# Attention stage of a fused transformer layer on eight cores: the rest of the QKV step (row norms, rotary embedding, its transposes) and the next tile's LayerNorm emitted behind the attention core instead of ahead of it

## Chip, cores and metric

One Trainium2 chip, all 8 cores, each with its own share of the sequence; nothing is exchanged between cores. The metric is the device time in microseconds (us) of the slowest core. Engines are named as in the profile: PE is TensorE's matmul stream, PEld its weight loads, DVE VectorE, ACT ScalarE, POOL GpSimd, SP SyncE; SPq, ACTq and POOLq are DMA issues of those engines.

## What is computed

One layer on x of shape 4 x 4096 x 1024, 16 heads of 64, attention limited to 128 positions on either side:

```
x = x + 0.5 * ffn(layernorm(x))
x = x + attn(layernorm(x))
x = x + 0.5 * ffn(layernorm(x))

attn: qkv = h @ Wqkv + b ; q, k = apply_rope(q), apply_rope(k)
      probs = softmax(q k^T / 8 + mask(|i-j| <= 128)) ; out = (probs v) @ Wo + bo
ffn:  xr, xk = mix of x and its row before with mu_r, mu_k
      r = sigmoid(xr Wr^T) ; k = relu(xk Wk^T)^2 ; out = r * (k Wv^T)
```

## The kernel before

Each core holds 20 tiles of 128 rows (a margin of 3 tiles ahead of its 16 and one behind). Three stages follow one another: the first FFN over all tiles (stage 1), attention (`emit_attn_stage`), the second FFN (stage 4). Tiles of x live in 8 slots of `xr_sb` and go to the DRAM scratch `xscr` between stages.

The program is written as five queues, one for each engine (`P.op("t"|"v"|"a"|"g"|"y", ...)` for PE, DVE, ACT, POOL and SP). An engine runs its queue strictly in the order of the calls; semaphores order the engines among themselves. So the place of a call in the Python text fixes its place in the engine's queue, and all instructions of one line of the loop below stand ahead of those of the next line on every engine that both use.

The attention stage runs over tiles j = 1 to 19. An iteration has these parts, in the kernel before in this order:

1. `emit_qkv(j)`: 6 blocks of 8 matmuls 128x512 plus one bias matmul (L600, L605) from `ln2fm` (LayerNorm output, features on partitions) into two PSUM banks, each evacuated by ACT (L624) to `qaug`, `kaug` or `vaug`. Then, in the same function, what is called the tail here: ACT squares q (L631), DVE sums it per head (L637) and clamps it (L642), ACT takes Ln and Exp (L644, L646), DVE multiplies (L650), DVE applies the rotary embedding to q and to k in six passes of 128x1024 (L662, L667, L672), and SP transposes q and k with DMAs (`qaug` to `qpl`, `kaug` to `kpl`).
2. `emit_ln2(j + 1)`: LayerNorm of the next tile: two ACT passes (L204, L207), four small DVE operations (L211 to L218), ACT Ln and Exp (L227, L228), one DVE pass (L234), and an SP transpose into `ln2fm`, for which the next `emit_qkv` waits.
3. `emit_attn_core(j - 2)`: for each of 16 heads three score matmuls (L704), ACT exp (L713), DVE gate (L718), three value matmuls two heads later (L731), and the result copied out by ACT (L741, even heads) or DVE (L746, odd heads). Then DVE divides by the row sums (L755, L759, 16 times L762) and SP transposes into `attnfm`. It needs the transposed q and k of tiles up to j - 1, so nothing of the tail of tile j.
4. `emit_wo(j - 3)`: 2 blocks of 8 matmuls 128x512 plus bias (L784, L789), each added by DVE to `xr_sb` (L795); then POOL writes the tile to `xscr`.
5. At j = 6 only: POOL issues three DMAs that cast the FFN weights from float32 to float16 in DRAM (`ffn16`). POOL issues them behind the write of tile 3, and they wait for the output projection of that tile.
6. `load_x(j + 5)`: POOL loads a further tile.

The core runs for j = 4 to 19 and the output projection for j = 5 to 19. Behind the loop ACT issues three loads of 2 MB that put the FFN weights into `warena`, and then come `emit_attn_core(18)`, `emit_wo(17)` and `emit_wo(18)`. `emit_attn_core(18)` is the only core that needs the tail of tile 19.

Of the kernel before, what the change touches and what calls it, by code (L numbers as in the profile page):

```python
# [18 lines left out]
QT0, QT1 = 2, 18  # L19
# [47 lines left out]
def build_nc():  # L67
# [53 lines left out]
    qsq_free = {0: []}  # L121
    qsq_waw = []
# [20 lines left out]
    for hf, snw in ((0, "gw0a"), (1, "gw0b")):  # L143
        P.op("g", GD(warena[:, :, 512 * hf:512 * (hf + 1)],
                     AP(wr_d.tensor, 512 * hf, [[DM, 128], [128 * DM, 8], [1, 512]])),
             incs=[(snw, 16)])
# [5 lines left out]
    for nmw, (i, wd) in (("gw1", (1, wk_d)), ("gw2", (2, wv_d))):  # L152
# [5 lines left out]
         incs=[("gwo", 16)])  # L158
    g_wo = ("gwo", P.n("gwo"))
    for o, i in ((gates_sb[:, :, :], gates_d), (mu_sb[:, :], mu_d), (bsel_sb[:, :], bsel_d)):  # L160
# [5 lines left out]
         waits=[a_misc], incs=[("v", 1)])  # L166
    for par in range(2):
        P.op("v", lambda v, par=par: v.tensor_tensor(S_sb[:, par, :], S_sb[:, par, :],
                                                     pm1_sb[:, :], ALU.mult),
             waits=[g_misc], incs=[("v", 1)])  # L170
    P.op("v", lambda v: v.tensor_scalar(Cq_sb[:, :, :], C_sb[:, :, :], 0.125, None, ALU.mult),
         waits=[g_misc], incs=[("v", 1)])
# [4 lines left out]
         waits=[g_misc, ("v", P.n("v"))], incs=[("s", 1)])  # L177
# [3 lines left out]
         waits=[("s", P.n("s"))], incs=[("v", 1)])  # L181
# [3 lines left out]
         waits=[("v", P.n("v"))], incs=[("s", 1)])  # L185
    P.op("a", lambda a: a.activation(kb2s[:, NH:2 * NH], kb2s[:, NH:2 * NH], AF.Exp, scale=0.5),
         waits=[("s", P.n("s"))], incs=[("s", 1)])
    with nc.allow_low_precision(reason="stabilizer scale; any nearby value is valid"):
        P.op("v", lambda v: v.tensor_scalar(kb2row[:, :], kb2s[:, NH:2 * NH], 14.2, -1.0,
                                            ALU.add, ALU.mult),  # L190
             waits=[("s", P.n("s"))], incs=[("v", 1)])
    P.op("t", lambda t: t.matmul(pb[7][:, 0:NH], ones1[0:1, :], kb2row[0:1, :],
                                 start=True, stop=True),
         waits=[("v", P.n("v"))], incs=[("t", 1)])
    P.op("v", lambda v: v.tensor_copy(nkb2b[:, :], pb[7][:, 0:NH]),
         waits=[("t", P.n("t"))], incs=[("v", 1)])
# [308 lines left out]
    def emit_attn_stage(barrier, t_s1_mm, t_s1, s1_slots, s1_spill):  # L505
        s2 = ExitStack()
        lsb = lambda n, s, d: s2.enter_context(nc.sbuf_tensor(n + "_s2", s, d))
        qaug = lsb("qaug", [128, 2 * DM], F16)
        kaug = lsb("kaug", [128, 2 * DM], F16)
# [14 lines left out]
             waits=list(barrier), incs=[("v", 1)])  # L524
        P.op("v", lambda v: v.memset(AP(kaug, 65, [[2 * DM, 128], [128, NH], [1, 63]]), 0.0),
             incs=[("v", 1)])
        P.op("v", lambda v: v.memset(AP(qaug, 65, [[2 * DM, 128], [128, NH], [1, 63]]), 0.0),
             incs=[("v", 1)])
        for sl in range(4):
            P.op("v", lambda v, sl=sl: v.memset(  # L530
                AP(vaug, sl * NH * 65 + 64, [[4 * NH * 65, 128], [65, NH], [1, 1]]), 1.0),
                incs=[("v", 1)])
# [12 lines left out]
        attnun_free = {0: []}  # L545
        tr_tok = {}
        v_evac = {}
        wo_spill = {}
        ln2_tok = {}
        norm_tok = {}  # L550
# [5 lines left out]
        def load_x(tl):  # L556
            sn = f"gl{tl % 8}"
            w = [slot_free[tl % 8]] if tl % 8 in slot_free else list(barrier)
            if P.n(sn) > 0:
                w.append((sn, P.n(sn)))  # L560
            P.op("g", GD(xr_sb[:, tl % 8, :], xscr[tl * 128:(tl + 1) * 128, :]),
                 waits=w, incs=[(sn, 16)])
            xtok[tl] = (sn, P.n(sn))
# [4 lines left out]
        for part, wkey in ((0, "r"), (1, "k"), (2, "v")):  # L568
# [5 lines left out]
                 waits=[("t", t_s1.get(wkey, t_s1_mm)), g_qkv16], incs=[(snq, 16)])  # L574
# [4 lines left out]
        def emit_ln2(j):  # L579
            par = j % 2  # L580
            sn = f"yl{par}"
            lt = emit_ln(xr_sb[:, j % 8, :], par, [xtok[j]])
            ln2_tok[j] = lt
            P.op("y", YT(ln2fm[:, par, :, :], ln_tm[:, par, :]),
                 waits=[("v", lt)] + ln2fm_free[par] +
                       ([(sn, P.n(sn))] if P.n(sn) > 0 else []),
                 incs=[(sn, 16)])
            lnT_free[par] = [(sn, P.n(sn))]
            y_ln2[j] = (sn, P.n(sn))

        def emit_qkv(j):
# [3 lines left out]
            ev = []  # L595
            for js in range(6):
                bk = js % 2
                for c in range(8):
# [5 lines left out]
                        waits=wm)  # L604
# [14 lines left out]
                else:  # L619
# [5 lines left out]
                     waits=w, incs=[("s", 1)])  # L625
# [2 lines left out]
            ln2fm_free[par] = [("t", toks[-1])]  # L628
            t_qkv_last[0] = toks[-1]
            v_evac[j] = ev[5]  # L630
            P.op("a", lambda a: a.activation(qsq[:, :],  # L631
                                             AP(qaug, 0, [[2 * DM, 128], [128, NH], [1, 64]]),
                                             AF.Square),
                 waits=[("s", ev[1])] + qsq_free[0] + qsq_waw[:], incs=[("s", 1)])
            qsq_waw[:] = [("s", P.n("s"))]
            s_sq = P.n("s")
            P.op("v", lambda v: v.tensor_reduce(qm[:, 0, :],  # L637
# [2 lines left out]
                 waits=[("s", s_sq)], incs=[("v", 1)])  # L640
# [4 lines left out]
                 waits=[("v", P.n("v"))], incs=[("s", 1)])  # L645
            P.op("a", lambda a: a.activation(qm[:, 1, :], qm[:, 1, :], AF.Exp, scale=0.5),  # L646
                 waits=[("s", P.n("s"))], incs=[("s", 1)])
            s_nrm = P.n("s")
            with nc.allow_low_precision(reason="stabilizer M col; any nearby value is valid"):
# [3 lines left out]
                    waits=[("s", s_nrm), ("v", v_pre)], incs=[("v", 1)])  # L653
            m_tok = P.n("v")
            par2 = (j + 1) % 2
            rope_tok = {}
            for which, aug, evw in (("q", qaug, ev[1]), ("k", kaug, ev[3])):
                CC = Cq_sb if which == "q" else C_sb
                SS = Sq_sb if which == "q" else S_sb
                dv = AP(aug, 0, [[2 * DM, 128], [128, NH], [1, 64]])  # L660
                sv = AP(aug, 32, [[2 * DM, 128], [128, NH], [-32, 2], [1, 32]])
                P.op("v", lambda v, dv=dv, par2=par2, CC=CC: v.tensor_tensor(  # L662
                    t1[:, :].rearrange("p (h d) -> p h d", h=NH), dv, CC[:, par2, :]
                    .rearrange("p (h d) -> p h d", h=NH), ALU.mult),
                    waits=[("s", evw)] + ([("v", v_cq)] if which == "q" else []),
                    fence=(which == "k"), incs=[("v", 1)])
                P.op("v", lambda v, sv=sv, par2=par2, SS=SS: v.tensor_tensor(  # L667
                    t2[:, :].rearrange("p (h b d) -> p h b d", h=NH, b=2), sv,
                    SS[:, par2, :].rearrange("p (h b d) -> p h b d", h=NH, b=2), ALU.mult),
                    incs=[("v", 1)])  # L670
                w = [("s", s_sq)] if which == "q" else []
                P.op("v", lambda v, dv=dv: v.tensor_tensor(  # L672
                    dv, t1[:, :].rearrange("p (h d) -> p h d", h=NH),
                    t2[:, :].rearrange("p (h d) -> p h d", h=NH), ALU.add),
                    waits=w, fence=True, incs=[("v", 1)])
                rope_tok[which] = P.n("v")
            sn = f"yt{j % 4}"
            P.op("y", YT(qpl[:, j % 4, :, :], qaug[:, :]),
                 waits=[("v", rope_tok["q"]), ("v", m_tok)] + qpl_free[j % 4] +
                       ([(sn, P.n(sn))] if P.n(sn) > 0 else []),  # L680
                 incs=[(sn, 16)])
            P.op("y", YT(kpl[:, j % 4, :, :], kaug[:, :]),
                 waits=[("v", rope_tok["k"])] + kpl_free[j % 4], incs=[(sn, 16)])
# [130 lines left out]
        emit_ln2(1)  # L814
        for j in range(1, NT):
            emit_qkv(j)
            if j + 1 < NT:
                emit_ln2(j + 1)
            if j == 1 or j == 19:
                slot_free[j % 8] = ("v", ln2_tok[j])  # L820
            if QT0 <= j - 2 <= QT1:
                emit_attn_core(j - 2)
            if QT0 <= j - 3 <= QT1:
                emit_wo(j - 3)
            if j == 6:
                for ii, wd in enumerate((wr_d, wk_d, wv_d)):
                    P.op("g", GD(ffn16[:, ii * DM:(ii + 1) * DM], wd),
                         waits=([("t", P.n("t"))] if ii == 0 else []), incs=[("gf6", 16)])
                g_ffn16[0] = P.n("gf6")
            if j + 5 < NT:  # L830
                load_x(j + 5)
        g_w4 = []
        for sn4, i in (("aw4r", 0), ("aw4k", 1), ("aw4v", 2)):
            P.op("a", AD(warena[:, :, i * DM:(i + 1) * DM],
                         ffn16[:, i * DM:(i + 1) * DM].rearrange("(c p) d -> p c d", p=128)),
                 waits=([("t", t_qkv_last[0]), ("gf6", g_ffn16[0])] if i == 0 else []),
                 incs=[(sn4, 16)])
# [12 lines left out]
         incs=[("gq6", 16)])  # L850
# [3 lines left out]
    if STAGES > 1:  # L854
        bar1 = mkbar()
        g_w4, s23_slots, s23_spill = emit_attn_stage(bar1, t_s1_mm, s1_lastW, s1_slots, s1_spill)
        if STAGES > 3:
            bar2 = mkbar()
            emit_ffn_stage(4, barrier=bar2, g_w=g_w4, slot_init=s23_slots, spill_prev=s23_spill)
# [108 lines left out]
```

How the kernel before makes its waits and increments, by code:

```python
    def replay(self, q, eng, sems):  # L55
        for waits, build, incs in self.qs[q]:
            for s, v in waits:
                eng.wait_ge(sems[s], v)
            inst = build(eng)
            for s, a, _ in incs:
                if inst is None:
                    eng.sem_inc(sems[s], a)
                else:
                    inst.then_inc(sems[s], a)
```

## Time and profile before

| what | value |
|---|---|
| three runs, median (lowest, highest) | 1599.52 us (1599.45, 1602.04) |
| profiled execution | 1598.26 us |
| its span, slowest core (core 6) | 1596.7 us |
| spans of the 8 cores | 1581.7 to 1596.7 us |
| granted TensorE clock, mean | 0.773 to 0.775 |
| busy share PE, PEld, DVE, ACT, POOL | 60%, 26%, 38%, 31%, 2% |
| chain that ended last | PE 38%, DVE 20%, DMA 13%, issue 10%, ACT 8% |

The span is the time from the first to the last instruction of a core; the profiled execution's own time has 1.6 us more around it. Busy shares are averages over stages with different limits: the FFN stages take about 0 to 450 us and 1290 to 1597 us, the attention stage about 467 to 1290 us. The granted clock is TensorE's, as a share of 2.4 GHz; 0.50 means 1.2 GHz. Times of a timeline row are in us from the span's start.

### The profile page before, as it was taken

Reading aid. Unit: us, or ns where it says so; the run is one execution under the profiler, and the core shown is the slowest. Engines: PE = TensorE matmul, PEld = TensorE weight load, DVE = VectorE, ACT = ScalarE, POOL = GpSimd, SP = SyncE. Lnnn points to the kernel's source line nnn. Section 1 sums busy time; section 2 is a strip of 40 time slices with the busy share of each in tenths; the row PEclk is TensorE's granted clock in tenths of the full one; section 3 lists DMA queues with packets and bytes.
Section 4 is the critical chain, followed back from the end, with each engine's and each line's share of the span. In section 5 each row is a group of like instructions: output and inputs, shape, how many; then the busy total and the mean of one; then the engine's idle time right before and its main releaser. Section 6 shows DMA issues by size and latency. Waiting matters only on the chain.

```text
span 1596.7 us, 18625 instructions; the slowest of 8 cores (1581.7 to 1596.7 us)
## 1 busy us (share of the span) xinstructions
PE 951.8 (60%) x4645; PEld 415.9 (26%) x4645; DVE 613.9 (38%) x1674; ACT 497.0 (31%) x1054; POOL 38.4 (2%) x71
## 2 busy tenths in 40 slices
PE   0066740776715637663576777777777626776676
PEld 0022310332301213332233333333333302332222
DVE  1065402444421134442234443333444525445542
ACT  0133320234102234331333333333343413432321
POOL 1000000000010000000000000000000010000000
PEclk9999875889866776775677777777777667888788
DMA  9914496331283122259332223223222661332322
GB/s 154 212 34 96 103 116 105 96 105 54 85 253 83 33 51 55 58 77 138 85 67 67 58 61 61 54 67 54 54 53 54 162 207 47 93 92 80 85 61 67
DMA packets 224373, 141.16 MB, mean 88 GB/s; under 512 B 195472, under 2 KB 197648, under 8 KB 224080
## 3 DMA queue, kind: packets, MB, share of 16 engines
q1 hardware_dynamic: 193088, 48.25, 16.6%
q0 software_dynamic: 16592, 50.08, 15.8%
q10 hardware_dynamic: 14592, 41.63, 7.7%
q8 instruction: 45, 0.74, 0.2%
q14 instruction: 56, 0.46, 0.1%
HBM read 86.47 MB, written 39.85 MB: 79 GB/s over the span
## 4 chain that ended last, share of the span: by engine, by line
PE 38%; DVE 20%; DMA 13%; issue 10%; ACT 8%; SPq 4%; another core or an unknown queue 3%; ACTq 2%; DVEq 1%; POOL 0%; POOLq 0%
PE pb L600 14%; PE pb L401 6%; PE pb L784 5%; PE pb L704 5%; DMA ln_fm_s<-ln_tm 4%; SPq L137 4%; DVE xkm_s L346 4%; PE pb L731 3%; DVE xrm_s L341 3%; DMA kfm_s<-kpre_s 3%; PE pb L605 2%; ACT qsq L207 2%; PE pb L369 2%; DMA ln2fm_s<-ln_tm 2%
## 5 line engine op out<-in xcount | busy, mean ns | idle before, releaser
L600 PE MATMUL pb<-warena,ln2fm_s 128*128 128x512 f16 x912 | 228.5, 396 | 109.3 <-DMA ln2fm_s<-ln_tm 109.3
L401 PE MATMUL pb<-warena,kfm_s 128*128 128x512 f16 x560 | 159.3, 449 | 170.8 <-DMA kfm_s<-kpre_s 170.8
L704 PE MATMUL pb<-qpl_s,kpl_s 65*128 65x128 f16 x816 | 121.7, 286 | 165.0 <-ACT probsT_s L713 162.8
L369 PE MATMUL pb<-warena,xrm_s 128*128 128x512 f16 x560 | 137.0, 401 | 125.0 <-DVE stats L211 51.6
L637 DVE TENSOR_REDUCE qm_s<-qsq 128x16 f32<-128x1024 f16 x19 | 23.2, 1220 | 333.3 <-ACT qsq L631 333.3
L713 ACT ACTIVATE probsT_s<-pb 128x384 bf16<-128x384 f32 x272 | 131.2, 490 | 53.0 <-PE pb L704 47.5
L600 PEld LDWEIGHTS pb<-warena,ln2fm_s 128*128 128x128 f16 x912 | 82.3, 100 | 224.6 <-issue 149.2
L401 PEld LDWEIGHTS pb<-warena,kfm_s 128*128 128x128 f16 x560 | 61.5, 112 | 265.6 <-issue 222.3
L369 PE MATMUL pb<-warena,xkm_s 128*128 128x512 f16 x560 | 126.6, 379 | 0.0
L379 ACT ACTIVATE r_sb_s<-pb 128x512 f16<-128x512 f32 x70 | 38.9, 595 | 277.9 <-DVE xr_sb L414 137.4
L204 ACT ACTIVATE ln_tm<-xr_sb 128x1024 f16<-128x1024 f32 x56 | 58.9, 1052 | 185.6 <-issue 63.9
L718 DVE TENSOR_TENSOR probsT_s<-probsT_s,gates_sb 128x256 bf16<-128x256 bf16 x272 | 77.9, 291 | 93.8 <-ACT probsT_s L713 67.3
L704 PEld LDWEIGHTS pb<-qpl_s,kpl_s 65*128 65x128 f16 x816 | 63.1, 116 | 186.7 <-issue 175.7
L369 PEld LDWEIGHTS pb<-warena,xrm_s 128*128 128x128 f16 x560 | 56.1, 102 | 202.1 <-issue 145.8
L731 PE MATMUL pb<-vaug_s,probsT_s 128*128 128x65 f16 x816 | 90.0, 235 | 24.9 <-DVE probsT_s L718 9.8
L624 ACT ACTIVATE qaug_s<-pb 128x512 f16<-128x512 f32 x38 | 22.7, 597 | 237.3 <-PE pb L605 237.3
L784 PE MATMUL pb<-warena,attnfm_s 128*128 128x512 f16 x272 | 90.9, 495 | 2.3 <-DMA attnfm_s<-attn_tm_s 1.9
L336 DVE TENSOR_TENSOR d_fm_s<-ln_fm_s 128x2048 f16<-128x2048 f16 x18 | 22.2, 1234 | 145.3 <-DMA ln_fm_s<-ln_tm 137.4
L731 PEld LDWEIGHTS pb<-vaug_s,probsT_s 128*128 128x128 bf16 x816 | 55.6, 116 | 68.0 <-issue 64.6
L369 PEld LDWEIGHTS pb<-warena,xkm_s 128*128 128x128 f16 x560 | 54.8, 98 | 66.0
L409 DVE SCALAR_TENSOR_TENSOR t_sb_s<-pb,r_sb_s 128x512 f32<-128x512 f32 x70 | 47.0, 687 | 52.8 <-PE pb L401 52.8
L234 DVE TENSOR_SCALAR ln_tm<-xr_sb,stats 128x1024 f16<-128x1024 f32 x56 | 43.9, 811 | 48.8 <-ACT stats L228 48.8
(82 smaller groups left out, 843.2 us busy)
## 6 DMA issues: line engine op xcount, KB each, us to landing
xr_sb<-xscr POOLq DMA_DIRECT2D x36, 512.0 KB, 4.5
xr_sb<-x ACTq DMA_DIRECT2D x20, 512.0 KB, 6.6
xscr<-xr_sb ACTq DMA_DIRECT2D x19, 512.0 KB, 3.3
xscr<-xr_sb POOLq DMA_DIRECT2D x17, 512.0 KB, 2.9
out<-xr_sb ACTq DMA_DIRECT2D x16, 512.0 KB, 2.6
wqkv<-wqkv POOLq DMA_DIRECT2D x1, 6144.0 KB, 63.2
warena<-wqkv ACTq DMA_DIRECT2D x3, 2048.0 KB, 29.8
warena<-ffn ACTq DMA_DIRECT2D x3, 2048.0 KB, 20.4
```

The costliest lines, as they stand in the source:

```text
L137: YT = lambda o, i: (lambda y: y.dma_start(o, i, transpose=True))
L204: P.op("a", lambda a: a.activation(ln_tm[:, par, :], x_ap, AF.Copy, accum_out=sl(0)), waits=list(waits) + lnT_free[par] + stats_free.pop(s ...
L341: P.op("v", lambda v, c=c, gp=gp, o=o: v.scalar_tensor_tensor(xrm2[:, gp, c, o:o + 256], d_fm[:, c, o:o + 256], negmu[:, c:c + 1], ln_fm[: ...
L346: P.op("v", lambda v, c=c, gp=gp, o=o: v.scalar_tensor_tensor(xkm2[:, gp, c, o:o + 256], d_fm[:, c, o:o + 256], negmu[:, 8 + c:9 + c], ln_ ...
L369: t.matmul(pb[bk][:, :], xm[:, gp, c, 128 * ti:128 * (ti + 1)], warena[:, c, woff + 512 * js:woff + 512 * (js + 1)], start=(c == 0), stop= ...
L401: P.op("t", lambda t, bk=bk, c=c, pp=pp, js=js: t.matmul(pb[bk][:, :], kfm[:, pp, c, :], warena[:, c, 2 * DM + 512 * js:2 * DM + 512 * (js ...
L600: P.op("t", lambda t, bk=bk, c=c, par=par, js=js: t.matmul(pb[bk][:, :], ln2fm[:, par, c, :], warena[:, c, 512 * js:512 * (js + 1)], start ...
L704: P.op("t", lambda t, sl=sl, h=h, ci=ci, par=par, bk=bk_sc: t.matmul(pb[bk][:, ci * 128:(ci + 1) * 128], AP(kpl, sl * NH * 128 + h * 128, ...
L713: P.op("a", lambda a, h=h, bk=bk_sc, hp=hp: a.activation(probsT[:, hp, :], pb[bk][:, 0:384], AF.Exp), waits=[("t", sc_tok[(i, h)])] + wp, ...
L718: P.op("v", lambda v, hp=hp, gi=gi: v.tensor_tensor(AP(probsT, hp * 384, [[4 * 384, 128], [256, 2], [1, 128]]), AP(probsT, hp * 384, [[4 * ...
L731: P.op("t", lambda t, sl=sl, h=h, ci=ci, hp=hp, bk=bk_pv: t.matmul(pb[bk][:, 0:65], AP(probsT, hp * 384 + ci * 128, [[4 * 384, 128], [1, 1 ...
L784: P.op("t", lambda t, bk=bk, c=c, par=par, js=js: t.matmul(pb[bk][:, :], attnfm[:, par, c, :], warena[:, c, 3 * DM + 512 * js:3 * DM + 512 ...
```

## The change

The tail is cut out of `emit_qkv` into a function of its own, `emit_qkv_tail`, and the loop calls the attention core ahead of it. The order on every queue becomes QKV matmuls and evacuations of j, core j - 2, tail of j, LayerNorm of j + 1, output projection j - 3. No instruction is added, removed or altered, and no wait either.

```diff
+        qkv_ev = {}
...
             v_evac[j] = ev[5]
+            qkv_ev[j] = (ev[1], ev[3])
+
+        def emit_qkv_tail(j):
+            ev1, ev3 = qkv_ev[j]
             P.op("a", lambda a: a.activation(qsq[:, :],
                                              AP(qaug, 0, [[2 * DM, 128], [128, NH], [1, 64]]),
                                              AF.Square),
-                 waits=[("s", ev[1])] + qsq_free[0] + qsq_waw[:], incs=[("s", 1)])
+                 waits=[("s", ev1)] + qsq_free[0] + qsq_waw[:], incs=[("s", 1)])
...
-            for which, aug, evw in (("q", qaug, ev[1]), ("k", kaug, ev[3])):
+            for which, aug, evw in (("q", qaug, ev1), ("k", kaug, ev3)):
...
         for j in range(1, NT):
             emit_qkv(j)
+            if QT0 <= j - 2 <= QT1:
+                emit_attn_core(j - 2)
+            emit_qkv_tail(j)
             if j + 1 < NT:
                 emit_ln2(j + 1)
             if j == 1 or j == 19:
                 slot_free[j % 8] = ("v", ln2_tok[j])
-            if QT0 <= j - 2 <= QT1:
-                emit_attn_core(j - 2)
             if QT0 <= j - 3 <= QT1:
                 emit_wo(j - 3)
```

## Rows read from the trace of the kernel before

All rows are of core 6, the slowest.

**Rows 1.** Waits between 653 and 1237 us: total us, times, longest.

```profile
PE pb L704 <- ACT probsT_s L713: 136.9, 21, 10.6
```

**Rows 2.** Timeline of iteration 9: start, us, engine, line, operation, [idle before <- releaser].

```profile
809.48 1.90 PE L600 MATMUL pb<-warena,ln2fm_s 128*128 128x512 f16 x8
...
822.38 0.51 PE L704 MATMUL pb<-qpl_s,kpl_s 65*128 65x128 f16 x6
...
823.15 1.05 ACT L631 ACTIVATE qsq<-qaug_s 128x1024 f16<-128x1024 f16 x1
824.30 1.22 DVE L637 TENSOR_REDUCE qm_s<-qsq 128x16 f32<-128x1024 f16 x1 [13.88 <-ACT qsq L631]
...
826.20 0.22 ACT L646 ACTIVATE qm_s<-qm_s 128x16 f32<-128x16 f32 x1
...
831.17 2.44 SPq L137 DMA_TRANSPOSE kpl_s<-kaug_s  x1
...
832.43 0.87 ACT L713 ACTIVATE probsT_s<-pb 128x384 bf16<-128x384 f32 x2
832.66 0.81 DVE L234 TENSOR_SCALAR ln_tm<-xr_sb,stats 128x1024 f16<-128x1024 f32 x1 [0.77 <-ACT stats L228]
...
844.77 0.33 PE L731 MATMUL pb<-vaug_s,probsT_s 128*128 128x65 f16 x3 [0.58 <-DVE attn_un_s L746]
...
846.18 2.69 DVE L762 TENSOR_SCALAR attn_tm_s<-attn_un_s,zs_s 128x64 f16<-128x64 f32 x16
...
849.27 0.69 DVE L795 TENSOR_TENSOR xr_sb<-pb,xr_sb 128x512 f32<-128x512 f32 x1 [0.40 <-PE pb L789]
...
851.18 1.90 PE L600 MATMUL pb<-warena,ln2fm_s 128*128 128x512 f16 x8
```

**Rows 3.** Timeline of iterations 3 and 4, DVE and PE rows.

```profile
560.20 1.22 DVE L637 TENSOR_REDUCE qm_s<-qsq 128x16 f32<-128x1024 f16 x1 [21.11 <-ACT qsq L631]
...
572.91 3.29 PE L600 MATMUL pb<-warena,ln2fm_s 128*128 128x512 f16 x8 [14.50 <-DMA ln2fm_s<-ln_tm]
...
578.60 1.90 PE L600 MATMUL pb<-warena,ln2fm_s 128*128 128x512 f16 x8
```

**Rows 4.** Busy time by stretch; the third number from the end is TensorE's granted clock.

```profile
826.00:828.00 2.00, 0.00 (x0) 0.00 (x0) 1.42 (x3) 1.91 (x5) 0.00 (x0) 0.50 0.00 0
...
1268.00:1269.00 1.00, 0.94 (x10) 0.52 (x9) 0.48 (x3) 0.91 (x3) 0.00 (x0) 0.84 1.06 383
```

**Rows 5.** Timeline, first exp and last value matmuls of `emit_attn_core(18)`.

```profile
1263.97 0.87 ACT L713 ACTIVATE probsT_s<-pb 128x384 bf16<-128x384 f32 x2 [7.62 <-PE pb L704]
...
1275.43 0.33 PE L731 MATMUL pb<-vaug_s,probsT_s 128*128 128x65 f16 x3 [0.49 <-DVE attn_un_s L746]
```

**Rows 6.** Timeline of PE, first QKV matmuls of iterations 5 and 19.

```profile
609.51 3.57 PE L600 MATMUL pb<-warena,ln2fm_s 128*128 128x512 f16 x8
...
1223.78 1.90 PE L600 MATMUL pb<-warena,ln2fm_s 128*128 128x512 f16 x8
```

**Rows 7.** Timeline around the weight cast, iterations 6 to 8.

```profile
696.29 0.54 POOL L135 DMA_DIRECT2D xscr<-xr_sb  x1 [37.58 <-DVE xr_sb L795]
...
735.58 23.26 SPq L137 DMA_TRANSPOSE kpl_s<-kaug_s  x1
...
764.61 3.57 PE L600 MATMUL pb<-warena,ln2fm_s 128*128 128x512 f16 x8 [28.72 <-DMA ln2fm_s<-ln_tm]
...
771.62 1.90 PE L600 MATMUL pb<-warena,ln2fm_s 128*128 128x512 f16 x8
```

**Rows 8.** Timeline of the attention stage's end, ACTq and PE.

```profile
1256.24 5.78 ACTq L136 DMA_DIRECT2D warena<-ffn  x3
...
1288.12 0.38 PE L789 MATMUL pb<-wob_sb,ones 1*128 1x512 f16 x1
```

**Rows 9.** Issue to landing of the three weight loads (min, median, max us).

```profile
DMA to landing us min/median/max: 10.4/20.4/25.2
```

**Rows 10.** Chain that ended last, its piece at 1260 us: start, us, what.

```profile
1260.70 16.60 DMA attnfm_s<-attn_tm_s
```

## Prediction

> **What bounds the kernel now.** I read three views. First the waits of the attention stage: in it PE's largest wait that a compute engine ends is that of the score matmuls for ACT's exp, 136.9 us in 21 waits, 10.6 us the longest [rows 1]. Once an iteration PE is held up for ten microseconds. Then one iteration in order of time [rows 2], in which everything repeats every 41.70 us (809.48 to 851.18):
>
> - QKV matmuls 809.48 to 822.38: 12.90 us, or 2.15 for each of the six blocks.
> - 822.38 to 832.43: 10.05 us. PE has issued the first two heads' scores and can do no more, since ACT takes the first exp only behind the tail and the next tile's LayerNorm. This is the gap that the change removes.
> - The core, from the first exp at 832.43 to the end of the last value matmuls at 845.10: 12.67 us.
> - The output projection, 845.10 to 851.18: 6.08 us, with the next QKV right behind it. PE waits for nothing there, because `ln2fm` had been ready since before the core.
>
> So PE's order sets the end, and the tail and LayerNorm are on that path once. Third, the busy time by stretch: in the gap TensorE's granted clock falls to 0.50, its 1.2 GHz level [rows 4]; I come back to it.
>
> **What the change moves.** No instruction is added or taken out, so the sum is one of positions.
>
> *The gap ahead of the core goes.* ACT starts the square at 823.15, so from then it could start the exp: 0.77 us after the QKV matmuls instead of 10.05. That is 9.28 us off.
>
> *The core is a little quicker.* One core in this trace follows dense matmuls directly, as all will: `emit_attn_core(18)`, 1263.97 to 1275.76 or 11.79 us, 0.88 less than 12.67 [rows 5]. Its clock stayed full for the first five microseconds and fell in the slice 1268 to 1269 (mean 0.84) [rows 4].
>
> *The gap comes back ahead of the next QKV.* The tail and the LayerNorm are now behind the core, and QKV(j + 1) needs the LayerNorm. Behind the last value matmuls at 845.10, DVE first has the core's normalisation in its queue, up to 848.87: 3.77 us. Then comes the tail's reduce. ACT's square is done by then and saves nothing, for ACT's next step waits for DVE. From reduce to the next QKV matmuls, where PE waits for just this, it is 560.20 to 572.91: 12.71 us [rows 3]. With 0.10 us between two DVE instructions the distance from the core's end to the next QKV is 3.77 + 0.10 + 12.71 = 16.58 us. The output projection, emitted behind it but free on PE, covers 6.08 of these; it is all the cover there is. PE idles about 10.5 us, no less than it did before. What DVE has behind the LayerNorm are the two residual adds of 0.69 us (849.27 is one of them); POOL's write of the tile and its next load wait for them, and both have four iterations of slack.
>
> *The QKV matmuls then start at half clock.* Today they follow the projection, which takes the slow start on itself. Where QKV starts out of a long gap, its first two blocks last 5.69 us (572.91 to 578.60) [rows 3] to 7.01 us (764.61 to 771.62) [rows 7] instead of 4.30: 1.39 to 2.71 us more, I take 2.05. The projection that now takes the slow part ahead of the gap gives nothing back, as it is in the shadow. The Trainium skill (TensorE: Matmul & The Clock Gate, Why this matters for your kernels) advises against idle gaps between matmul bursts, since the clock drops to half in them; the 0.50 of rows 4 agrees, and it speaks against this change, which puts the gap ahead of the larger burst. By that page the loss would be what I take from the rows.
>
> An iteration becomes 12.90 + 2.05 + 0.77 + 11.79 + 16.58 = **44.09 us**.
>
> **The sum, by stretches.**
>
> - Iterations 9 to 18 (809.48 to 1223.78): 414.30 us become 440.9: +26.6.
> - Iteration 4 has no projection, so before it had no wait behind its core at all: 572.91 to 609.51 is 36.60 us. It becomes 44.09 with its own slow start of 1.39 in place of 2.05, 43.43: +6.8.
> - Iterations 5 to 7 hold the weight cast. From 609.51 to POOL's write of tile 3 at 696.29 it is 86.78 us [rows 6, 7]. From there the cast fills the DMA engines: a transpose's issue takes 23.26 us instead of 2.44, and QKV(8) starts 68.3 us after the write, at 764.61, after a wait of 28.72. In the changed kernel that write stands behind the residual adds, so behind the LayerNorm's DVE pass: 9.17 (833.47 less 824.30) + 2 x 0.69 + about 0.5 for POOL = 11.1 us from the reduce, 1.6 ahead of QKV(7). `ln2fm` for tile 7 is then in flight already and escapes the cast. Up to the write it is 2 x 44.09 - 1.6 = 86.6, no change. The transposes of tile 7 come later in the cast, when it is nearly over; QKV(8) can't start before they are through: 68.3 us or up to 3 more. I take +1.5, rounded for the whole to +1.3.
> - Iteration 8: 44.87 to 44.09: -0.8.
> - The end, QKV(19) to the last projection matmul: 1223.78 to 1288.50, 64.7 us. Here the tail of tile 19 loses its cover: core 18 needs it, and core 17 no longer stands between. To the end of core 17 it is 27.5 us (12.90 + 2.05 + 0.77 + 11.79). Without any contention k's transpose has landed after at most 16.58 more (the LayerNorm's goes behind it on SP). Then 0.5 to the exp, 12.67 for a core from a cold clock, and 3.77 (normalisation) + 3.54 (DVE's end to PE's start, 12.71 - 9.17) + 4.30 (projection): 68.9, or +4.2. But ACT issues the three weight loads right behind the tail's Exp (826.42, 2.12 us behind the reduce), so 6.0 us behind core 17, ahead of both transposes. Before, they were issued at 1256.24, when q and k of tile 19 had long landed, and the last landed 25.2 us after its issue [rows 8, 9]; a transpose of half the size issued into them took 16.60 us to land [rows 10]. If k lands 16.6 after its issue (3.87 + 6.87 behind core 17), the end is +15; if both wait for the last load (6.0 + 25.2 + 2.44 + 3.5 = 37.1 instead of 16.58), +24.8. I take +20, between these and nearer neither.
>
> Sum: 26.6 + 6.8 + 1.3 - 0.8 + 20 = +53.9 us. On the profiled execution's 1598.26 us that gives 1652.2; the median of the runs is 1.3 us higher, so **1653 us**. The FFN stages aren't touched and shift as they are.
>
> The Trainium skill (Trainium Kernel Development and Optimization, Key Constraints) says that DMAs from SP, ACT and POOL run on the same 16 engines and interleave. The 23.26 us transpose agrees that they aren't independent; pure interleaving at the end would put it nearer +15.
>
> **Rivals.**
>
> 1. *The end is not contended.* The q transpose is issued within three microseconds of the first load and might get ahead of most of it. For it: a 256 KB transpose landed in 16.60 us while 6 MB took 25. Against it: those 16.60 us are two thirds of the loads' own time, for half the bytes of either transpose that counts here. The end costs +4, the total is 1637.
> 2. *The cast catches the LayerNorm of tile 7.* The margin is only 1.6 us plus the cast's own start. If `ln2fm` is delayed to the cast's end, QKV(7) starts 68.3 us after the write instead of 1.6 before it was due, so some 67 more, and iteration 7 falls from about 68 to 44: +43, or 1696 us. It decides once the write of tile 3 is issued some 3 us ahead of where I put it.
> 3. *The clock stays full.* The projection is dense and stands right before the gap, and the core starts at full clock. If the clock lasted through core and gap, QKV would save its 2.05 and the core another 0.9, and an iteration would be 41.1: ten of them -2.9, iteration 4 +4.5, 5 to 7 -4.6, iteration 8 -3.7, end between +0.3 and +16. That is 1593 to 1609 us, and this is the side on which the kernel would be faster. Against it: the clock fell inside core 18 and in every gap of ten microseconds [rows 4]. It decides only if no gap lowers the clock; saving the slow start alone leaves an iteration at 42.0, still above 41.4.
> 4. *The order changes nothing that counts*, since PE's idle time only moves: break-even needs 2.7 us less in each iteration. Time 1599. Slow start and normalisation, 2.05 + 3.77, are the terms that speak against it.
>
> **How the numbers follow.** Forecast 0.65, rival 1 0.18, rival 2 0.08, rival 3 0.05 (0.02 faster, the rest slower), rival 4 0.02 (same), and 0.02 for an unforeseen stall that makes it slower still. The slow start's bounds (1.39 and 2.71) move the sum by 10 us either way and the end's by 5, so the forecast's own range is 1641 to 1668. With rival 1 and a little contention of the tile's write with `ln2fm` (0.5 us in 15 gaps) the range is 1631 to 1677. Within 0.2%, 3 us, a measurement can't tell it from no change. Slower 0.95, same 0.03, faster 0.02.
>
> **What the changed profile would show.** Right: exp starts 0.8 us behind QKV; PE waits 10 us for `ln2fm` once an iteration, some 15 times; the first QKV block takes 3.6 us at clock 0.50; iterations of 44 us; transposes of tile 19 landing 20 us or more after issue and core 18 late. Wrong: QKV blocks of 1.90 us behind the gap (rival 3), core 18 within 17 us of core 17's end (rival 1), or a gap of over 50 us ahead of QKV(7) (rival 2).

## The result and the profile after

The changed kernel is slower: 1663.02 us median of nine runs (1657.7 to 1679.92) against 1601.83 of ten (1599.45 to 1618.56), a ratio of 1.0404 with a 95% interval of 1.0368 to 1.044. Its profiled execution took 1660.81 us with a slowest core of 1659.3 us; the forecast was 1653 us (1631 to 1677). I read core 6 again (span 1659.1 us), so that its rows stand against [rows 1 to 10] core by core. Line numbers are one higher in `emit_qkv` (L600 is now L601) and five higher from the tail on (L631 is L636, L784 is L789); each run below has line numbers of its own.

PE's waits between 653 and 1262 us (total us, times, longest) are the counterpart of [rows 1]:

```profile
PE pb L601 <- DMA ln2fm_s<-ln_tm: 162.9, 13, 36.5
...
PE pb L709 <- ACT probsT_s L718: 13.7, 13, 1.3
```

The waits for ACT's exp fall from 136.9 to 13.7 us in all, and a wait for the transposed LayerNorm, which from iteration 5 on had occurred only in the cast before, takes their place: some 10.5 us in each iteration, and 36.5 in the cast. Iteration 9 in order of time, the counterpart of [rows 2]:

```profile
817.37 3.57 PE L601 MATMUL pb<-warena,ln2fm_s 128*128 128x512 f16 x8 [10.05 <-DMA ln2fm_s<-ln_tm]
821.41 2.40 PE L601 MATMUL pb<-warena,ln2fm_s 128*128 128x512 f16 x8
824.06 1.90 PE L601 MATMUL pb<-warena,ln2fm_s 128*128 128x512 f16 x8
...
833.43 0.87 ACT L718 ACTIVATE probsT_s<-pb 128x384 bf16<-128x384 f32 x2
...
845.04 0.33 PE L736 MATMUL pb<-vaug_s,probsT_s 128*128 128x65 f16 x3 [0.40 <-DVE attn_un_s L751]
...
845.41 3.57 PE L789 MATMUL pb<-warena,attnfm_s 128*128 128x512 f16 x8
...
846.44 2.69 DVE L767 TENSOR_SCALAR attn_tm_s<-attn_un_s,zs_s 128x64 f16<-128x64 f32 x16
849.05 1.21 DVE L642 TENSOR_REDUCE qm_s<-qsq 128x16 f32<-128x1024 f16 x1
...
858.40 1.56 SPq L137 DMA_TRANSPOSE ln2fm_s<-ln_tm  x1
860.02 0.54 POOL L135 DMA_DIRECT2D xscr<-xr_sb  x1 [40.35 <-DVE xr_sb L800]
...
861.89 3.57 PE L601 MATMUL pb<-warena,ln2fm_s 128*128 128x512 f16 x8 [10.08 <-DMA ln2fm_s<-ln_tm]
```

QKV begins at half clock (3.57 us for eight matmuls, then 2.40, then 1.90), the exp comes 0.77 us behind QKV's end at 832.66, and from the last value matmuls (845.37) it is 16.52 us to the next QKV. The reader can see why in three rows: DVE's normalisation (846.44), the tail's reduce behind it (849.05), and the LayerNorm's transpose at 858.40, for which QKV waits. In the gap and behind it the granted clock (third number from the end) is 1.2 GHz:

```profile
858.00:861.00 3.00, 0.00 (x0) 0.00 (x0) 1.42 (x3) 0.00 (x0) 0.54 (x1) 0.50 1.16 229
862.00:865.00 3.00, 3.00 (x8) 0.91 (x6) 0.00 (x0) 0.00 (x0) 0.53 (x1) 0.50 0.21 78
```

The end, the counterpart of [rows 8, 10] (timeline of SP, ACT and PE):

```profile
1298.56 11.16 SPq L137 DMA_TRANSPOSE qpl_s<-qaug_s  x1
1309.88 10.68 SPq L137 DMA_TRANSPOSE kpl_s<-kaug_s  x1
```
```profile
1295.81 6.52 ACTq L136 DMA_DIRECT2D warena<-ffn  x3
```
```profile
1324.33 0.80 PE L709 MATMUL pb<-qpl_s,kpl_s 65*128 65x128 f16 x6 [28.18 <-DMA kpl_s<-kaug_s]
```

The weight loads go out 2.75 us ahead of q's transpose, both transposes take about 11 us to issue instead of about 2, and PE stands for 28.18 us ahead of core 18. The chain that ended last shows how that wait is made up (start, us, what): k's transpose stands behind the issue of q's on SP and then lands in 14.00 us.

```profile
1298.56 11.16 SPq L137
1309.88 14.00 DMA kpl_s<-kaug_s
1323.88 0.45 issue
```

The cast, the counterpart of [rows 7] (POOL, SP and PE):

```profile
700.48 0.54 POOL L135 DMA_DIRECT2D xscr<-xr_sb  x1 [40.01 <-DVE xr_sb L800]
```
```profile
738.64 24.86 SPq L137 DMA_TRANSPOSE qpl_s<-qaug_s  x1
763.65 3.46 SPq L137 DMA_TRANSPOSE kpl_s<-kaug_s  x1
767.31 1.23 SPq L137 DMA_TRANSPOSE ln2fm_s<-ln_tm  x1
```
```profile
772.74 3.57 PE L601 MATMUL pb<-warena,ln2fm_s 128*128 128x512 f16 x8 [36.54 <-DMA ln2fm_s<-ln_tm]
```

Stretch by stretch, core 6 of either trace:

| stretch | before | after | difference | forecast |
|---|---|---|---|---|
| to QKV(4) | 572.91 | 570.36 | -2.6 | 0 |
| iteration 4 | 36.60 | 43.42 | +6.8 | +6.8 |
| iterations 5 to 7, cast | 155.10 | 158.96 | +3.9 | +1.3 |
| iteration 8 | 44.87 | 44.63 | -0.2 | -0.8 |
| iterations 9 to 18 | 414.30 | 445.40 | +31.1 | +26.6 |
| QKV(19) to last projection | 64.72 | 86.08 | +21.4 | +20 |
| from there to stage 4's first matmul | 39.2 | 40.8 | +1.6 | 0 |
| rest | 269.0 | 269.4 | +0.4 | 0 |
| sum | | | +62.4 | +53.9 |

### The profile page after: what moved, and what is told of

Same layout as the page of the kernel before. It is cut to its first block, busy times and chain, and to the rows that moved or that the text cites. A ratio compares the mean times of both kernels' runs of the same rounds, so it can differ in the third digit from the quotient of the medians.

```text
span 1659.3 us, 18625 instructions; the slowest of 8 cores (1650.6 to 1659.3 us)
## 1 busy us (share of the span) xinstructions
PE 983.7 (59%) x4645; PEld 416.8 (25%) x4645; DVE 612.9 (37%) x1674; ACT 496.2 (30%) x1054; POOL 38.4 (2%) x71
## 4 chain that ended last, share of the span: by engine, by line
PE 36%; DVE 22%; DMA 15%; issue 9%; ACT 7%; SPq 5%; another core or an unknown queue 3%; ACTq 2%; DVEq 1%; POOL 0%; POOLq 0%
PE pb L601 15%; PE pb L401 6%; PE pb L709 6%; SPq L137 4%; DMA ln2fm_s<-ln_tm 4%; PE pb L736 4%; DMA ln_fm_s<-ln_tm 4%; DVE xkm_s L346 3%; PE pb L369 3%; DVE xrm_s L341 3%; DMA kfm_s<-kpre_s 3%; DVE attn_tm_s L767 3%; PE pb L606 2%; ACT qsq L207 2%
## 5 line engine op out<-in xcount | busy, mean ns | idle before, releaser
L601 PE MATMUL pb<-warena,ln2fm_s 128*128 128x512 f16 x912 | 249.7, 423 | 271.0 <-DMA ln2fm_s<-ln_tm 271.0
L401 PE MATMUL pb<-warena,kfm_s 128*128 128x512 f16 x560 | 163.0, 457 | 164.9 <-DMA kfm_s<-kpre_s 164.9
L369 PE MATMUL pb<-warena,xrm_s 128*128 128x512 f16 x560 | 141.0, 410 | 125.8 <-DVE stats L211 51.3
L601 PEld LDWEIGHTS pb<-warena,ln2fm_s 128*128 128x128 f16 x912 | 86.5, 105 | 400.9 <-issue 334.9
L709 PE MATMUL pb<-qpl_s,kpl_s 65*128 65x128 f16 x816 | 117.6, 278 | 46.7 <-DMA kpl_s<-kaug_s 27.2
L736 PE MATMUL pb<-vaug_s,probsT_s 128*128 128x65 f16 x816 | 86.6, 229 | 16.9 <-DVE attn_un_s L751 6.6
L789 PE MATMUL pb<-warena,attnfm_s 128*128 128x512 f16 x272 | 91.7, 498 | 1.0 <-DMA attnfm_s<-attn_tm_s 0.5
L736 PEld LDWEIGHTS pb<-vaug_s,probsT_s 128*128 128x128 bf16 x816 | 52.1, 112 | 63.3 <-issue 59.1
L341 DVE SCALAR_TENSOR_TENSOR xrm_s<-d_fm_s,negmu,ln_fm_s 128x256 f16<-128x256 f16 x144 | 58.6, 479 | 2.1
```

Source lines behind the costliest of these rows:

```text
L341: P.op("v", lambda v, c=c, gp=gp, o=o: v.scalar_tensor_tensor(xrm2[:, gp, c, o:o + 256], d_fm[:, c, o:o + 256], negmu[:, c:c + 1], ln_fm[: ...
L369: t.matmul(pb[bk][:, :], xm[:, gp, c, 128 * ti:128 * (ti + 1)], warena[:, c, woff + 512 * js:woff + 512 * (js + 1)], start=(c == 0), stop= ...
L401: P.op("t", lambda t, bk=bk, c=c, pp=pp, js=js: t.matmul(pb[bk][:, :], kfm[:, pp, c, :], warena[:, c, 2 * DM + 512 * js:2 * DM + 512 * (js ...
L601: P.op("t", lambda t, bk=bk, c=c, par=par, js=js: t.matmul(pb[bk][:, :], ln2fm[:, par, c, :], warena[:, c, 512 * js:512 * (js + 1)], start ...
L709: P.op("t", lambda t, sl=sl, h=h, ci=ci, par=par, bk=bk_sc: t.matmul(pb[bk][:, ci * 128:(ci + 1) * 128], AP(kpl, sl * NH * 128 + h * 128, ...
L736: P.op("t", lambda t, sl=sl, h=h, ci=ci, hp=hp, bk=bk_pv: t.matmul(pb[bk][:, 0:65], AP(probsT, hp * 384 + ci * 128, [[4 * 384, 128], [1, 1 ...
```

## Experiments

Ratios are to the kernel before, run on the same chip, each with its 95% interval; the changed kernel stands at 1.0404. All core traces are of that kernel's slowest core unless said otherwise.

**1. Weight loads that wait (e1_loads_wait).**

```diff
-            P.op("a", AD(warena[:, :, i * DM:(i + 1) * DM],
+            P.op("g", GD(warena[:, :, i * DM:(i + 1) * DM],
...
-                 waits=([("t", t_qkv_last[0]), ("gf6", g_ffn16[0])] if i == 0 else []),
+                 waits=([("t", t_qkv_last[0]), ("gf6", g_ffn16[0]), tr_tok[19]] if i == 0 else []),
```

> The changed kernel with one edit: the three loads of the FFN weights behind the loop are issued by POOL and wait for the transposes of tile 19, so that these run on free DMA engines. Theory (the end pays mostly for the contention of transposes with the loads): PE's wait for k ahead of core 18 falls from 27.2 us to about 10.6, both transposes are issued in 2 to 2.5 us instead of 10 to 11, the transpose of core 18's output now falls into the loads and gives back up to 5 us; total some 11 us (8 to 17) below the changed kernel, ratio to the kernel before about 1.033. Rival (the end pays for the lost cover alone, the chain behind core 17 being that long): the wait stays at 25 us or more and the time within 3 us of the changed kernel.

Measured: ratio 1.0275 (1.0238 to 1.0313). Timeline of core 3, SP and PE:

```profile
1301.32 1.99 SPq L137 DMA_TRANSPOSE qpl_s<-qaug_s  x1
1303.46 3.23 SPq L137 DMA_TRANSPOSE kpl_s<-kaug_s  x1
```
```profile
1309.35 0.80 PE L709 MATMUL pb<-qpl_s,kpl_s 65*128 65x128 f16 x6 [10.44 <-DMA kpl_s<-kaug_s]
...
1332.91 2.73 PE L789 MATMUL pb<-warena,attnfm_s 128*128 128x512 f16 x8 [4.09 <-DMA attnfm_s<-attn_tm_s]
```

The wait falls from 26.8 us (core 3 of the changed kernel) to 10.44, a new wait of 4.09 us appears at the last projection, whose transpose now falls into the loads, and QKV(19) to the last projection matmul takes 73.3 us instead of 84.7: 11.4 less, as expected. The runs' ratio gives some 20 us less; the intervals leave 9 to 32. So 16 of the 27 us of that wait came with the loads, and 10 are the uncovered chain itself. The edit changes both the engine that issues the loads and the time when they go out; the two were not taken apart.

**2 and 3. Matmuls in the gap (e2_warm, e2b_warm_longer).**

```diff
+            if 4 <= j < NT - 1:
+                for di in range(34):
+                    P.op("t", lambda t, j=j, di=di: t.matmul(
+                        pb[2][:, :], ln2fm[:, j % 2, di % 8, :],
+                        warena[:, di % 8, 0:512], start=True, stop=True),
+                        waits=(bank_free[2] if di == 0 else []))
+                P.op("t", lambda t, j=j: t.matmul(
+                    pb[2][:, :], ln2fm[:, j % 2, 0, :], warena[:, 0, 0:512],
+                    start=True, stop=True), incs=[("t", 1)])
```

That is 35 matmuls; the second run has `range(45)`, so 46.

> The changed kernel with 35 more 128x512 matmuls per iteration (j = 4 to 18) behind the output projection, into a PSUM bank that is free then, results unused: they fill the gap ahead of the next QKV and nothing else. Theory (QKV pays 2.05 to 2.3 us an iteration for starting at half clock): the first QKV block lasts 2.15 us instead of 3.6 to 4.1, iterations of 42.2 us instead of 44.5, 14 of them give some 30 us back, total about 1630, ratio 1.02. Rival (the slow start is hidden by something else, or more TensorE work lowers the clock elsewhere): no more than 8 us back.

> As the run with 35 extra matmuls in the gap, but with 46, since those ended 2.4 to 3.5 us ahead of the QKV matmuls and in most iterations the clock had fallen by then; where it had not, the iteration took some 42 us. Theory (QKV's start at half clock costs 2.05 to 2.4 us an iteration): now nearly every first QKV block is issued within 2.2 us, iterations of 42.1 us, about 1632 us in all, ratio 1.019. Rival: the iterations stay at 44.

Measured: 1.0322 (1.0291 to 1.0352), then 1.0222 (1.0204 to 1.0239). The first was half a miss: outside iterations 5 and 8 the filling left PE idle for 2.6 to 3.8 us ahead of QKV, and in all of these but one the first block was slow, wholly or in part. Its trace has both outcomes side by side (first rows of QKV(10), whose first eight matmuls took 1.89 us, and of QKV(11), 3.56 us):

```profile
860.86 1.46 PE L601 MATMUL pb<-warena,ln2fm_s 128*128 128x512 f16 x6 [2.57 <-DMA ln2fm_s<-ln_tm]
903.26 2.28 PE L601 MATMUL pb<-warena,ln2fm_s 128*128 128x512 f16 x5 [3.16 <-DMA ln2fm_s<-ln_tm]
```

With 46 matmuls every QKV but the two behind the longest waits (4.17 us in iteration 5, 27.48 in the cast) starts at full clock, here QKV(10):

```profile
860.14 1.89 PE L601 MATMUL pb<-warena,ln2fm_s 128*128 128x512 f16 x8 [0.81 <-DMA ln2fm_s<-ln_tm]
```

Core ends at 801.28 and 1226.43 us, ten iterations apart, give 42.5 us each against 44.5. That is the slow start, isolated: 2.0 us an iteration, and by the ratios some 29 us in all (21 to 38 by the intervals). The distance from core to QKV stays as it was (16.9 us on average against 16.8), so the filling hides nothing else.

**4. Normalisation behind the LayerNorm (e3_norm_late).**

```diff
+            if QT0 <= j - 2 <= QT1:
+                emit_norm(j - 2)
             if QT0 <= j - 3 <= QT1:
                 emit_wo(j - 3)
```

`emit_norm` holds L760 to L767 of the changed kernel and the transpose behind them, taken out of the core.

> The changed kernel with the core's normalisation (two small DVE operations, 16 of 128x64, and the transpose behind them) emitted behind the LayerNorm of tile j + 1 instead of ahead of the tail; all else alike. Theory (DVE's 3.77 us of normalisation lie on the path from the core to the next QKV): the gap from the last value matmuls to the next QKV goes from 16.5 to 12.8 us, in 14 iterations and at the end, -55 us, about 1606, ratio 1.003. Rival (another wait, ACT's or the transposes', takes its place): less than 20 us back.

Measured: 1.0138 (1.0103 to 1.0174), 43 us below the changed kernel where 55 were expected. Timeline of core 7:

```profile
886.09 1.06 ACT L637 ACTIVATE qsq<-qaug_s 128x1024 f16<-128x1024 f16 x1
...
886.21 0.33 PE L737 MATMUL pb<-vaug_s,probsT_s 128*128 128x65 f16 x3 [0.42 <-DVE attn_un_s L752]
...
887.24 1.22 DVE L643 TENSOR_REDUCE qm_s<-qsq 128x16 f32<-128x1024 f16 x1 [0.37 <-ACT qsq L637]
```

Here ACT's square ends after the core, and the reduce waits for it: it starts 0.70 us behind the last value matmuls, which the normalisation had covered. In iterations 9 to 18 the distance from core to QKV averages 14.4 us instead of 16.8, 2.4 of the 3.8 us. The square explains 0.7 of the rest. Another 0.5 stands on the LayerNorm's transpose, by the same means: it is issued 0.2 us later behind DVE's pass, and QKV starts 0.4 us later behind the issue (3.83 against 3.46). Why it does, no run shows.

**5. LayerNorm ahead of the core, tail behind it (e4_ln_ahead).**

```diff
             emit_qkv(j)
+            if j + 1 < NT:
+                emit_ln2(j + 1)
             if QT0 <= j - 2 <= QT1:
                 emit_attn_core(j - 2)
             emit_qkv_tail(j)
-            if j + 1 < NT:
-                emit_ln2(j + 1)
```

> Order QKV(j), LayerNorm(j+1), core(j-2), tail(j), projection(j-3): of what was moved only the tail stays behind the core. Theory: no PE wait for the LayerNorm ahead of QKV; a gap of about 4.5 us ahead of the core; and a new wait, since the evacuation of q of the next tile must wait until k of this tile is transposed (single qaug and kaug), some 15.5 us behind the core, so that PE stops about 5.5 us behind the second QKV block. 12.9 + 4.7 + 12.2 + 6.1 + 5.7 = 41.6 us an iteration, like the kernel before, and the end still contended: about 1620, ratio 1.01. Rival (the tail is free behind the core, as the core of its own iteration doesn't need it): iterations of 36 us, about 1535.

Measured: 1.0287 (1.0256 to 1.0318); iterations take 44.3 us, 2.7 more than expected. The rival fell, and the new wait is there as forecast, 5.87 us (SP, ACT and PE rows of core 3):

```profile
848.88 2.00 SPq L137 DMA_TRANSPOSE kpl_s<-kaug_s  x1
853.76 1.08 ACT L625 ACTIVATE qaug_s<-pb 128x512 f16<-128x512 f32 x2 [9.63 <-DMA kpl_s<-kaug_s]
854.50 1.86 PE L601 MATMUL pb<-warena,ln2fm_s 128*128 128x512 f16 x4 [5.87 <-ACT qaug_s L625]
```

What my sum had left out is what follows that wait: the third block starts at half clock, 3.57 us instead of 1.90, and with the next block that is 2.2 us more. A gap is paid twice where QKV's matmuls stand behind it, in the middle of QKV as well as ahead of it.

**6 and 7. LayerNorm ahead of QKV (e5_ln_before_qkv, e6_ln_before_core_before).** Both move `emit_ln2(j + 1)` to the head of the loop; the first keeps the order tail, core of the kernel before, the second the changed order core, tail.

> The order of the kernel before (tail ahead of the core), but LayerNorm(j+1) emitted ahead of QKV(j), so that ACT and DVE do it under matmuls. Theory (the gap of the kernel before is the chain of both, and the LayerNorm is the part that need not lie there): exp of head 0 starts some 4 us behind QKV instead of 10, but the gates wait for DVE's rotary passes until 8.7 us behind QKV; gap and core together 19 instead of 22.7 us, iterations of 38 us, no contention at the end; about 1535 us, ratio 0.96. Rival (ACT's evacuations of QKV wait behind the LayerNorm's Ln and Exp and hold PE back by as much): 1580 or more.

> The changed order with LayerNorm(j+1) ahead of QKV(j): order LayerNorm(j+1), QKV(j), core(j-2), tail(j), projection. Theory: no PE wait for the LayerNorm at all; what remains of the change is the wait of q's evacuation for k's transpose (single buffers), 5.9 us behind the second QKV block, with a restart at half clock of 2.2 us: 12.9 + 5.9 + 2.2 + 12.7 + 6.1 = 39.8 us an iteration, the end contended as in the changed kernel; about 1588 us, ratio 0.99. Rival (a 15 us chain behind the core stays on the path in another guise): iterations of 44 us, 1640.

Measured: 0.9668 (0.9651 to 0.9685) and 0.9887 (0.9862 to 0.9911). Iterations 9 to 18 average 39.2 us and 39.9 us, the latter worked out between 775.80 and 1174.70. In the first, exp of head 0 stands 3.96 us behind QKV (874.63 against 870.67). In the second PE's waits between 653 and 1180 us have no LayerNorm left; the evacuation of q has taken over:

```profile
PE pb L601 <- ACT qaug_s L625: 97.6, 12, 35.4
```

So the changed order is worth something once the LayerNorm is out of the way (39.9, with QKV taking 6 to 9 us longer than its 12.97 for waits and slow starts), but the old order with the same relief is faster: by 0.7 us an iteration, and most of all at the end, where core 18 waits 28.52 us for k in the second run and not at all for k in the first.

**8. Two buffers for q and k (e7_two_buffers).** `qaug` and `kaug` twice, the evacuation waiting for the transposes of tile j - 2; the tables `Cq_sb` and `Sq_sb` make room and exp gets `scale=0.125`; what these two do by themselves was not measured.

> The run before this one with two buffers each for q and k ahead of the transposes (qaug, kaug); to make room the scaled rotary tables are dropped and the factor 1/8 goes into exp's scale. Theory (then nothing of the tail is waited for by PE in its own iteration): 12.9 + 12.7 + 6.1 = 31.8 us an iteration, PE never idle between QKV, core and projection; the cast and the end remain as they were; about 1450 us, ratio 0.905. Rival (DVE or the transpose queue becomes the bound): iterations of 36 us or more, 1510.

Measured: 0.9412 (0.9379 to 0.9444). This time the rival held: iterations of 36.5 us. Waits of core 5, 757 to 1122 us:

```profile
ACT stats L219 <- DVE stats L210: 46.0, 10, 4.6
...
PE pb L596 <- ACT qaugb_s L620: 16.1, 5, 3.8
PE pb L596 <- ACT qaug_s L620: 14.5, 5, 3.2
```

ACT stands 4.6 us in the LayerNorm's Ln until DVE has been through normalisation, tail and residual adds, and the evacuation of QKV stands behind it. The bound is the order on ACT, not DVE's work: with the same work in another order the next run takes 32.0 us an iteration.

**9 and 10. LayerNorm two tiles ahead, and the bulk DMAs moved (e8_ln_two_ahead, e9_loads_and_cast).**

```diff
+        emit_ln2(2)
         for j in range(1, NT):
-            if j + 1 < NT:
-                emit_ln2(j + 1)
             emit_qkv(j)
             if QT0 <= j - 2 <= QT1:
                 emit_attn_core(j - 2)
+            if j + 2 < NT:
+                emit_ln2(j + 2)
             emit_qkv_tail(j)
...
-            if j == 6:
+            if j in (6, 9, 12):
```

The last two lines are of the second run alone: one weight is cast at each of the three iterations. Its weight loads at the end are those of experiment 1.

> The run with two buffers (qaug, kaug), with LayerNorm(j+2) emitted between core(j-2) and tail(j) instead of LayerNorm(j+1) ahead of QKV(j). In the run before, ACT's evacuation of the first QKV block stood behind the LayerNorm's Ln, which waits until DVE has done normalisation, tail and residual adds; PE stopped 3 us and restarted at half clock. Theory: that wait goes, iterations of 32 to 33 us instead of a mean of 36.5, some 50 us less, about 1455 us, ratio 0.91. Rival (core(j-1) then waits for k, whose transpose is 2.5 us later): iterations of 35 us or more, 1490.

> The run before this one with the two pieces of DMA traffic moved away from the transposes: the FFN weight loads issued by POOL and waiting for tile 19's transposes, and the weight cast split into three DMAs at iterations 6, 9 and 12. Theory (transposes behind bulk DMA traffic are what holds PE there): PE's wait ahead of core 18 falls from 27 to about 10 us, the wait of over 25 us in the cast to three of up to 10; 20 to 30 us less, about 1430, ratio 0.893. Rival: the three casts stop PE three times as long as one did a third; then only the end gives, 10 us.

Measured: 0.9088 (0.9071 to 0.9105) and 0.8887 (0.8832 to 0.8943), medians 1453.42 and 1418.11 us, against 1599.6. Iterations of the first average 32.0 us (734.11 to 1054.35). In the second PE's waits for k's transposes between 653 and 1060 us no longer have a long one (before the edit 30.4 us in the cast):

```profile
PE pb L705 <- DMA kpl_s<-kaug_s: 12.0, 3, 5.6
...
PE pb L705 <- DMA kpl_s<-kaugb_s: 7.9, 2, 5.5
```

Its iterations with a piece of the cast take 37 us instead of 31 to 34, so the split pays about three times 5 us where the undivided cast had one wait of 5.9 and one of 30.4, and the wait ahead of core 18 is 9.83 us instead of 28.39. By the medians the two edits give 35 us, somewhat more than expected.

## Why the prediction was right

It held in its mechanism and in nearly all its terms; the total was 8.5 us short of the profiled execution and 10 short of the runs' median.

- *The gap is moved, not removed.* Shown: 10.05 us ahead of the core [rows 2] became 10.05 to 11.2 ahead of QKV. Rival 4 (nothing changes) is refuted by the two terms that come on top.
- *Distance from core to QKV, 16.58 us.* Measured 16.52 in iteration 9 and 16.8 as the mean of iterations 9 to 18. That the normalisation is part of it was shown by taking it off the path: 2.4 us an iteration, less than its length.
- *"ACT's square is done by then and saves nothing".* Right with the normalisation ahead of the reduce; without it the square is late by 0.7 us.
- *Slow start, 2.05 us.* QKV took a mean of 14.94 us in these ten iterations, 2.04 over 12.90, and filling the gap gave 2.0 back. The term was the middle of two instances 1.3 us apart, so a match to 0.01 us is luck; the single iterations lie between 1.8 and 2.4. Rival 3 fell: the clock is at 0.50 in the gap.
- *Core, 0.77 + 11.79 us from QKV's end.* Measured 12.77, 0.2 more. With 0.25 for the distance above this is the whole miss of iterations 9 to 18, 4.5 us. One instance that was a little short, core 18 [rows 5], had stood for all.
- *Iteration 4, +6.8.* Measured +6.8.
- *The cast.* POOL's write of tile 3 was issued at 700.48, 2.1 us ahead of QKV(7), where I had 1.6, and `ln2fm` escaped; rival 2 did not come. But QKV(8) starts 72.3 us behind the write, not 69.8: q's transpose was issued at 738.64 and took 24.86 us, and k's and the LayerNorm's came behind it. The cast was not "nearly over" then, and the term was 2.5 us too small.
- *The end, +20.* Measured +21.4. The run with waiting loads shows that 16 us of k's wait came with the loads, so rival 1 fell too; it takes 73.3 us there, 8.6 more than before (core 3 against core 6), of which 4.09 are the new wait, which agrees with +4.2 without contention. But +20 was set between two cases, and k came by neither of them. The lower had k issued 10.74 us behind core 17 and landing in 16.6; in fact q's issue of 11.16 us held SP, k was issued 19.8 us behind and landed in 14.00. The slow issue stood in [rows 7] and was left out of this term; that the middle fits so well is in part luck. The sign "landing 20 us or more after issue" came for q's transpose alone (21.9).
- *Rival 4's break-even.* 2.7 us less an iteration evens out iterations 9 to 18 alone; for the whole +53.9 it takes 3.6 in each of fifteen.
- 2 us more between the last projection and the end of the program I had put at nothing, and 2.6 less ahead of QKV(4), where the program is unchanged. No run here tells whether these are more than the difference between two executions.

## What to carry to other kernels

When a chain is moved off one place in an in-order queue, find the next instruction that needs its result, and the cover between the two; if the cover is shorter than the chain plus whatever now stands ahead of it, the gap has only moved. Ask then which matmul burst stands behind the gap, since it pays for the slow clock. What helped was to take the part that is needed first (the LayerNorm) out of the chain: 0.9668 in the old order, 0.9887 in the changed one. Two buffers for q and k brought the changed order to 0.9412 and the LayerNorm two tiles ahead to 0.9088, 32 us an iteration instead of 41. The old order with two buffers and the LayerNorm two tiles ahead was not run, so it is not shown that the changed order has a part in these 32 us; what speaks for it are the 3.96 us that exp still waited in the old one.

## What the runs showed of the hardware

- Behind PE gaps of 2.6 to 3.8 us, with dense matmuls ahead of them, the clock was still full once in thirteen iterations of the shorter filling: 1.89 us for the first eight matmuls behind a wait of 2.57 us, but 3.56 us behind 3.16. In the longer filling, with waits of up to 1.63 us, they took 1.89 us each time.
- A DMA transpose among bulk traffic can be slow in its issue already: q's and k's took 10 to 11 us among the weight loads and 18 to 25 among the undivided cast, against 1.9 to 2.4. Of two behind each other in the cast it was in one case the first alone that paid (24.86 and 3.46 us). With one weight cast at a time (`e9_loads_and_cast`) no issue took more than 3.8 us.
- The changed core begins at full clock, behind QKV's dense matmuls, and doesn't keep it: the granted clock is 1.00 from 832 to 836 us, 0.53 to 838 and 0.50 from 838 to 840 (core 6, iteration 9). Before, with the gap ahead of it, it was 0.50 from 833 to 836 us already.
